# Two edge stages and a node stage of a graph network: three sum banks in the first, sums side by side in the second, whole transposes after it

## The edit

In the first edge stage the sums take banks 0, 1 and 5 in turn (the last of 16 takes bank 1), and each waits only for the last add that read its own bank. Bank 5 comes free because the second layer of the weight network now writes where the first layer wrote, in bank 4. In the second edge stage the sums of the two halves of a block's inputs, which were in the lower and the upper partitions, are laid out so that a column block of 128 holds what one transpose can turn; a tile has seven matmuls, where it had six. In the nodes' stage four 128 x 128 transposes take the place of sixteen 64 x 64 matmuls by the identity, and the four matmuls by w2 write their results in another order.

```diff
 ...
         s_wd = [c.sem(f"e0_s_wd{k}") for k in range(GR)]
         block = ctx.enter_context(nc.Block())
         rec = c.rec
+        sum_bank = [(0, 1, 5)[u % 3] for u in range(UN - 1)] + [1]
+        back = [next(k for k in range(1, UN) if sum_bank[u - k] == sum_bank[u]) for u in range(UN)]
 
         @block.sync
         def _(sp):
 ...
             def layer2(g_, k):
                 act.wait_ge(s_l2, g_ + 1)
                 wait(act, s_wt, g_ - GR + 1)
-                nc.scalar.activation(h2[:, k % GR, :], bank[5][:, 0:2 * P], ACT.Silu,
+                nc.scalar.activation(h2[:, k % GR, :], bank[4][:, P:3 * P], ACT.Silu,
                                      scale=float(MUL) ** -0.5).then_inc(s_h2, 1)
 
             def weigh(i, j, u):
 ...
                 b = dve.value_load(c.bucket_of[0:1, bass.ds(j, 1)], min_val=0, max_val=NK)
                 dve.wait_ge(s_mm, j + 1)
                 dve.wait_ge(s_acc, j + 1)
-                v.tensor_tensor(flat(acc, b), flat(acc, b), bank[u % 2][:, 0:P + 1], ALU.add).then_inc(s_acc, 1)
+                v.tensor_tensor(flat(acc, b), flat(acc, b), bank[sum_bank[u]][:, 0:P + 1], ALU.add).then_inc(s_acc, 1)
 
             def tile(i, u, last):
                 j, g_, k, at = i * UN + u, i * GR + u // GM, u // GM, u % GM
 ...
             def turn(g_, k):
                 pe.wait_ge(s_at, g_ + 1)
                 wait(pe, s_h1, g_)
+                wait(pe, s_h2, g_)
                 nc.tensor.transpose(bank[4][0:GM * NB, 0:P], attr[:, k % GR, :], c.ident[:, :]).then_inc(s_tp, 1)
 
             def layer1(g_, k):
 ...
             def layer2(g_, k):
                 pe.wait_ge(s_h1, g_ + 1)
                 wait(pe, s_h2, g_)
-                mm(bank[5][:, 0:2 * P], w2[:, :], h1[:, k % GR, :], start=True, stop=True).then_inc(s_l2, 1)
+                mm(bank[4][:, P:3 * P], w2[:, :], h1[:, k % GR, :], start=True, stop=True).then_inc(s_l2, 1)
 
             def weights(g_, k, pair):
                 if pair == 0:
 ...
                 pe.wait_ge(s_weighed, j + 1)
                 if u % OG == 0:
                     pe.wait_ge(s_oh, i * (UN // OG) + u // OG + 1)
-                wait(pe, s_acc, j)
+                wait(pe, s_acc, j + 2 - back[u])
                 for side in range(2):
                     at = slice(side * MB, (side + 1) * MB)
-                    r = mm(bank[u % 2][at, 0:P + 1], oh[:, u % (2 * OG), :], g[:, u, side * P:(side + 1) * P + 1],
+                    r = mm(bank[sum_bank[u]][at, 0:P + 1], oh[:, u % (2 * OG), :], g[:, u, side * P:(side + 1) * P + 1],
                            start=True, stop=True)
                 r.then_inc(s_mm, 1)
 
 ...
                 if u % 2 == 0:
                     pe.wait_ge(s_prod, q + 1)
                 wait(pe, s_acc, j - 7)
-                low, high, of = bank[u % 8][0:MB, :], bank[u % 8][MB:P, :], prod[:, u % 4, :, :]
+                low = bank[u % 8][0:MB, 0:4 * MUL].rearrange("p (b f) -> p b f", f=MUL)
+                high = bank[u % 8][MB:P, 0:4 * MUL].rearrange("p (b f) -> p b f", f=MUL)
+                of, one, by = prod[:, u % 4, :, :], oh[:, u % (2 * OG), :], ohs[:, u % 4, :, :]
                 pe.wait_ge(s_ohs, j + 1)
-                mm(low[:, 0:4 * MUL], oh[:, u % (2 * OG), :], of[:, 0:4, :].rearrange("p b f -> p (b f)"),
-                   start=True, stop=True)
-                mm(high[:, 0:2 * MUL].rearrange("p (b f) -> p b f", f=MUL), ohs[:, u % 4, 0, :], of[:, 4:8:3, :],
-                   start=True, stop=False)
-                for d in range(1, 3):
-                    mm(high[:, (1 + d) * MUL:(2 + d) * MUL], ohs[:, u % 4, d, :], of[:, 7, :], start=False, stop=False)
-                for d in range(1, 3):
-                    r = mm(high[:, 0:MUL], ohs[:, u % 4, d, :], of[:, 4 + d, :], start=False, stop=d == 2)
+                mm(low[:, 0:4:2, :], one, of[:, 0:2, :], start=True, stop=False)
+                mm(high[:, 0:4:2, :], one, of[:, 2:4, :], start=True, stop=False)
+                mm(low[:, 1:4:2, :], by[:, 0, :], of[:, 4:8:3, :], start=False, stop=False)
+                mm(high[:, 1, :], by[:, 1, :], of[:, 7, :], start=False, stop=False)
+                mm(high[:, 3, :], by[:, 2, :], of[:, 7, :], start=False, stop=True)
+                mm(low[:, 1, :], by[:, 1, :], of[:, 5, :], start=False, stop=False)
+                r = mm(low[:, 1, :], by[:, 2, :], of[:, 6, :], start=False, stop=True)
                 r.then_inc(s_agg, 1)
 
             each_round(pe, sums)
 ...
                     pe.wait_ge(s_low, t - 1)
                     pe.wait_ge(s_high, t - 1)
                 for h in range(2):
-                    for k in range(4):
-                        for side in range(2):
-                            at = slice(side * MB, (side + 1) * MB)
-                            r = nc.tensor.matmul(bank[2 * (t % 2) + h][at, k * MB:(k + 1) * MB],
-                                                 acc[at, 2 * t + h, k * MUL:(k + 1) * MUL], c.ident[at, at],
-                                                 start=True, stop=True)
+                    for k in range(2):
+                        r = nc.tensor.transpose(bank[2 * (t % 2) + h][:, k * P:(k + 1) * P],
+                                                acc[:, 2 * t + h, k * P:(k + 1) * P], c.ident[:, :])
                 r.then_inc(s_tp, 1)
 
             turn(0)
 ...
                 pe.wait_ge(s_high, t + 1)
                 if t >= 2:
                     pe.wait_ge(s_add, t - 1)
-                for k in range(4):
-                    r = nc.tensor.matmul(bank[4 + t % 2][0:NP_, k * MUL:(k + 1) * MUL], cols_in[:, t % 2, k, :],
+                for k, to in enumerate((0, 2, 1, 3)):
+                    r = nc.tensor.matmul(bank[4 + t % 2][0:NP_, to * MUL:(to + 1) * MUL], cols_in[:, t % 2, k, :],
                                          w2[:, min(k, 1), :], start=True, stop=True)
                 r.then_inc(s_mm, 1)
 
```

## The computation

```python
def _L0_gnn_ref(x, filters, edge_row, edge_col, edge_weight):
    XF = jnp.matmul(x, filters)
    msgs = edge_weight[:, None] * XF[edge_col]
    return jax.ops.segment_sum(msgs, edge_row, num_segments=N_NODES)

def _L1_gnn_ref(...):
    h = silu(edge_attr @ fc_w1 / sqrt(8)); h = silu(h @ fc_w2 / 8); w = h @ fc_w3 / 8
    wA, wB, wC, wD = jnp.split(w, 4, axis=1)
    ...
    m0a = wA * es * sh0
    m0b = wD * jnp.einsum('eud,ed->eu', ev, sh1) * INV_SQRT3
    m1a = wB[:, :, None] * es[:, :, None] * sh1[:, None, :]
    m1b = wC[:, :, None] * ev * sh0[:, :, None]
    ns = segment_sum(concat([m0a, m0b], 1), src); nv = segment_sum(concat([m1a, m1b], 1), src)
    ...                                  # times rsqrt(max(degree, 1))
    os_ = ns @ w2_s * inv2 + sc_s
    ov = jnp.einsum('nud,uv->nvd', nv, w2_v) * inv2 + sc_v
    ...                                  # root mean square norm, gains

x = x + gnn0(ln(x)) + mix0(ln(x));  x = x + slice_attention(ln(x))
x = x + gnn1(ln(x)) + mix1(ln(x));  x = x + mixture_of_8_experts(x)      # 2 experts per token
```

## Baseline

| | |
|---|---|
| median of 3 runs | 3211.34 us (3209.56 to 3218.41) |
| profiled execution | 3219.77 us, span 3218.0 us |
| TensorE matmul / weight load busy | 65% / 47% of the span |
| VectorE, ScalarE, GpSimd busy | 56%, 32%, 46% |
| first edge stage: first and last gather start | 648.5 and 1261.8 us; last sums start at 1281.2 us |
| second edge stage: first and last gather start | 2080.8 and 2696.4 us; last sums start at about 2712.8 us; gathers 473.3 us busy |
| nodes' stage, from one tile to the next | 2745.59 to 2749.36 us: 3.77 us |
| granted TensorE clock, 1100 to 1200 us | 0.97, with 80 gathers started |
| granted TensorE clock, 700 to 1100 us | 0.82, 0.90, 0.88, 0.91 per 100 us, with 74 to 76 gathers in each |

### Its profile

How to read it: one execution, slowest core, us unless ns; L and a number is a source line. 1 busy time by engine, 2 the same in 40 slices (tenths; PEclk the granted TensorE clock), 3 DMA queues, 4 the chain that set the end, 5 groups by cost and what they waited for, 6 DMA issues and landing times. The chain is left out here.

```text
span 3218.0 us, 56258 instructions
## 1 busy us (share of the span) xinstructions
PE 2096.5 (65%) x15275; PEld 1506.2 (47%) x15275; DVE 1798.3 (56%) x3851; ACT 1037.3 (32%) x3259; POOL 1492.3 (46%) x1511
## 2 busy tenths in 40 slices
PE   5430000089898887896688599866666665936997
PEld 1330000044444443765434288755555555934665
DVE  7610000145555554595598788788888885275332
ACT  1000000055455554251344200065555553211333
POOL 0877777576667775000000000177777774002554
PEclk8555555588889998897899799999999998558999
DMA  3100000155556667000011344476666665042333
GB/s 139 45 6 7 6 7 6 53 176 188 191 191 197 202 205 170 8 0 19 28 34 33 74 106 107 112 229 197 199 199 198 197 196 97 1 140 83 58 55 48
DMA packets 168665, 338.55 MB, mean 105 GB/s; under 512 B 40824, under 2 KB 103531, under 8 KB 168040
## 3 DMA queue, kind: packets, MB, share of 16 engines
q1 hardware_dynamic: 99944, 197.35, 19.3%
q0 software_dynamic: 68608, 139.81, 17.8%
HBM read 244.06 MB, written 92.96 MB: 105 GB/s over the span
## 5 line engine op out<-in xcount | busy, mean ns | idle before, releaser
L543 POOL DMA_INDIRECT e_g<-y_rows,dst_all x464 | 473.3, 1020 | 657.4 <-POOLq L1356 513.9
L543 POOL DMA_INDIRECT g<-z_rows,dst_all x464 | 441.8, 952 | 187.9 <-issue 132.1
L306 POOL DMA_INDIRECT rec_sorted<-rec_in,row x416 | 419.6, 1009 | 201.6 <-issue 130.6
L1960 ACT ACTIVATE e_ohs<-e_oh,rec 128x64 f32<-128x64 f32 x1392 | 358.9, 335 | 273.4 <-PE bank L2034 134.2
L2027 PE MATMUL bank<-e_prod,e_oh 128*64 128x256 f32 x928 | 280.6, 418 | 251.4 <-DVE e_prod L1991 250.4
L734 PE MATMUL bank<-ident,e_attr 128*32 128x128 f32 x116 | 35.0, 301 | 461.9 <-DVE e_w L684 452.0
L712 DVE TENSOR_TENSOR acc<-acc,bank 128x129 f32 x464 | 134.5, 290 | 295.6 <-PE bank L766 226.2
L766 PE MATMUL bank<-g,oh 128*64 128x129 f32 x1856 | 216.1, 318 | 64.2 <-DVE acc L712 49.7
L680 DVE TENSOR_TENSOR x<-x,z 125x6400 f32<-125x6400 f32 x1 | 6.8, 6825 | 430.9 <-PEq L171 430.9
L649 ACT ACTIVATE g<-g,rec 128x256 f32<-128x256 f32 x464 | 233.7, 504 | 32.0 <-DMA g<-z_rows,dst_all 28.8
L734 PEld LDWEIGHTS bank<-ident,e_attr 128*32 128x32 f32 x116 | 11.1, 96 | 488.2 <-DVE e_w L684 452.7
(11 more groups left out here) (422 smaller groups left out, 4633.7 us busy)
## 6 DMA issues: line engine op xcount, KB each, us to landing
w_rows<-e_wout SPq DMA_DIRECT2D x116, 512.0 KB
e_w<-w_rows SPq DMA_DIRECT2D x116, 512.0 KB
mx_shf<-q_rows SPq DMA_DIRECT2D x192, 125.0 KB, 3.2
ex_w<-in_L_ffn_W SPq DMA_DIRECT2D x16, 512.0 KB, 10.0
rec<-rec_sorted SPq DMA_DIRECT2D x2, 3712.0 KB, 12.3
g<-z_rows,dst_all POOLq DMA_INDIRECT x464
e_g<-y_rows,dst_all POOLq DMA_INDIRECT x464
rec_sorted<-rec_in,row POOLq DMA_INDIRECT x416, 2.1
```

The source lines that it names most:

```text
L306: nc.gpsimd.indirect_dma_start(out=c.rec_dram, out_offset=bass.IndirectOffsetOnAxis(ap=row[0:n, t:t + 1], axis=0), in_=rec_in[0:n, t, :], ...
L543: nc.gpsimd.indirect_dma_start(out=slots[j % UN], out_offset=None, in_=table, in_offset=bass.IndirectOffsetOnAxis(ap=c.dst_all[:, j:j + 1] ...
L1960: r = nc.scalar.activation(ohs[:, u % 4, d, :], oh[:, u % (2 * OG), :], ACT.Copy, scale=flat(rec, j)[:, R_SH + 1 + d:R_SH + 2 + d])
```

## On the chip

Change in run time: -1.4%.

The changed kernel takes 3170.01 us (median; 3165.22 to 3177.38) against 3214.88 us for the kernel before (3209.56 to 3229.35): a ratio of 0.9855, with a 95% interval of 0.9816 to 0.9895. That is 45 us less; the prediction had 3211 - 45 = 3166 us, from the median of the three runs known then. The two terms of that sum did not come as they were forecast.

The account below looks back on a forecast made before the run. The prediction took GpSimd to bound both edge stages and TensorE the nodes' stage. Its terms for the three stages in order gave 3211 - 25 - 0 - 20 = 3166 us, with a range of 3142 to 3190 us.

Parts of the forecast that it names:

- The two terms of that sum: Gains forecast from 3211 us: 25 us in the first edge stage and 20 us in the nodes' stage.
- The step on the first edge stage: First edge stage: a third bank removes most of TensorE's waits for adds; of GpSimd's 40.4 us of waits, 25 us go.
- The way to the other side: Edge stages: lower clock undoes the bank's gain, seventh matmul reaches the path; about 3222 us; slower by over 0.3%: 0.03.
- The step on the second edge stage: Second edge stage: GpSimd's issue sets the pace, so one more weight load per tile on TensorE stays hidden, 0 us.
- The step on the nodes' stage: Nodes' stage: TensorE is the limit; four transposes take 1.0 to 1.2 us, saving 0.8 us per tile, 20 us in all.

## Review

### Why the total was right and its parts were not

**The main cause of the outcome** is the nodes' stage, which shrank from 88.5 to 35.6 us (first to last result); the kernel as a whole went from 3214.88 to 3170.01 us. Two things make it up. A tile has 4 transposing instructions in place of 32 that turn 64 x 64 pieces, which takes it from 3.77 to 2.43 us at the same granted clock of 0.50 (1.2 GHz), about 30 us in all. And the clock, which stayed at 0.50 for the whole stage with the 64 x 64 pieces, now rises to 1.00 (2.4 GHz) some 11 us into the stage, which takes a tile to 1.27 us, about 23 us more. The split into 30 and 23 us is an estimate from these tile times. With the second edge stage's layout and the transposes alone, the banks left as before, the kernel took 3159.46 us against 3213.85 us, so this part carries the whole gain.

**The clock follows from the change.** When four whole 128 x 128 transposes per tile were added to the unchanged pieces, the clock rose from 0.50 to 1.00 some 13 us into the stage's unbroken stretch of matmuls, the same 800 piece instructions fell from 311 to 232 ns on average, and the kernel took 3182.62 us, 31 us less than before for more work. Whole blocks turned by plain matmuls in place of transposes brought the clock up too (3173.80 us), so it isn't the kind of instruction. In all, the clock of this stage rose in four traces of four with whole blocks, 6 to 16 us into that stretch, and stayed at 0.50 in three of three with the pieces alone. What in the whole blocks does it is open: in the stage behind this one, 125 x 128 transposes between matmuls of eight columns kept TensorE busy without a gap from 2807 to 2834 us in the changed kernel, at a granted clock of 0.50. The page "TensorE: Matmul & The Clock Gate" of the Trainium skill, section "Part 1: The HAM clock gate", says that "the default state is throttled, and activity releases the throttle", and its table of states gives a busy TensorE 2.4 GHz. The rise after some 11 us of unbroken work fits the first part. This stage of the kernel before doesn't fit the second: TensorE was busy without a gap for the 91 us from 2724 to 2815 us and was granted 0.50 throughout. Here the measurement decides, and busy time in the profile doesn't show that the upper clock will be granted.

**The step on the first edge stage failed.** The prediction said that a third bank removes most of TensorE's waits for adds and that GpSimd, which sets the pace, wins 25 us by it. The waits fell by only a quarter, from 49.7 to 37.5 us, and GpSimd's waits for the sums rose from 40.4 to 50.1 us. With the third bank and the shared bank 4 alone the kernel took 3222.92 us against 3213.85 us, a ratio of 1.0028 (1.0003 to 1.0052). The step took 25 of the 40.4 us that GpSimd waited as owed to the adds, without asking when TensorE lost its 49.7 us. Where the clock is high, GpSimd's own 1.25 us per tile is nearly the whole limit and a wait of TensorE for an add costs little. In the kernel before, 16.2 of the 49.7 us lay between 1100 and 1250 us, where the clock was 0.97 or more and GpSimd waited only 5.1 us for the sums. Only 6.3 us lay between 750 and 850 us, where the clock was about 0.8 and GpSimd waited 15.5 us. These windows suggest, and no run isolates it, that GpSimd's waits come mostly from TensorE's own matmuls at the lower clock, which a bank doesn't shorten.

**The way to the other side was seen, but as unlikely.** The prediction named a lower clock for a TensorE that waits less, and gave it little chance. That is what the first edge stage shows: in three traces with three sum banks the mean clock from 700 to 1250 us was 0.87 to 0.88, in four with two banks 0.91 to 0.94, and the gathers started over 620 to 626 us against 604 to 613 us. Over whole executions the mean clock was 0.817 in ten runs with the third bank alone and 0.824 in 16 runs of the kernel before. Moving the second layer into the shared bank, with its new wait and with two sum banks, changed nothing (3210.23 us, 0.9989 with 0.9964 to 1.0015), so the loss goes with the third bank. That the clock is the link is read from traces and runs that agree, and no run sets the clock by itself; what makes the chip grant less was not taken apart. The loss stayed near 9 us, and the forecast that it would reach the second edge stage as well did not come true.

**The step on the second edge stage held.** The prediction said that a seventh matmul per tile stays hidden behind GpSimd. GpSimd waited 3.7 us for products and 139.9 us for its own issue, and the gathers started over 614.7 us, before 615.6 us. The other two traces with seven matmuls have 616.2 and 618.2 us, the other three with six 615.9 to 616.6 us.

**The step on the nodes' stage named the right limit and the wrong size.** The prediction said that TensorE is the limit and that four transposes take 1.0 to 1.2 us, so that a tile wins 0.8 us and the stage 20 us. The eight passes by w2 that it priced them from take 1.93 us, of which half is 0.97 us, so it was generous by its own row. At the same clock the four transposes take 0.85 us (2728.21 to 2729.06 us), and the eight matmul instructions by w2 that follow take 1.58 us in place of 1.87 us, so a tile wins 1.34 us, 30 to 34 us in all. The term that was missing altogether is the clock: every duration in the sum was read at 0.50 and taken over. The nodes' stage gave 33 us more than forecast; the banks gave 34 us less, 9 us of loss in place of 25 us of gain. The two errors nearly cancelled by luck, and that is why the total came out 4 us from the forecast.

### What to carry to other kernels

When a change replaces small matmuls by whole-array ones in a stretch where TensorE is busy and yet granted 0.50, price both levels of the clock, since everything else that TensorE does there gets faster too. Count the upper one as possible and not as given: in the stage behind this one near-whole blocks didn't bring it. A buffer that removes a wait is worth what the engine that sets the pace was losing at that very moment; compare the two engines' waits window by window, with the clock beside them, before the totals are subtracted. And a total that comes out right is no proof of its terms: here the parts had to be run apart to see that one gave everything and the other nothing.

### What the runs showed of the hardware that was not expected

- TensorE busy without a gap on 64 x 64 and 128 x 125 float32 work stayed at the granted clock of 0.50 for 91 us. With four whole 128 x 128 transposes added per tile, the clock rose to 1.00 after some 13 us, and the tile fell from 3.77 to 2.54 us.
- TensorE busy without a gap from 2807 to 2834 us on 125 x 128 transposes and matmuls of eight columns was granted 0.50 in the changed kernel.
- The delay from the start of the unbroken stretch to the upper clock differed from trace to trace: 11 and 16 us with whole transposes, 13 us with pieces and transposes, 6 us with whole blocks as matmuls.
- A kernel with added work was faster: 3182.62 us against 3213.85 us, a ratio of 0.9904 (0.9876 to 0.9931).
- Removing waits of TensorE in a stage paced by another engine went with a lower mean clock: 0.87 to 0.88 with three sum banks, 0.91 to 0.94 with two.
